# Expert products scattered back to token order, and keys masked one tile at a time

## What was changed

The made rows now lie in token order: each slot's row carries the token's row number and its 6 slot codes (a row grows from 192 to 201 floats), VectorE works out from them where a slot's product belongs, and GpSimd scatters each block of 128 products as soon as `yb` has it (32 indirect DMAs). `made_rows` grows from 4097 to 12288 rows, must be zero where nothing is written, and is read back with plain DMAs of SyncE, two per group. The zeroing transfers stand on SyncE's queue ahead of the first loads of x. In the cross attentions the masked keys are copied tile by tile (128 columns), scores of a tile wait for its own 8 copies, and keys and values change places in PSUM.

```diff
+        row = D + E0 + 8 + 1
@@ memory
-        made_rows = nc.dram_tensor("made_rows", [SLOTS + 1, D], ...)
+        made_rows = nc.dram_tensor("made_rows", [ROWS, D], ...)      # ROWS = T * TOP0 = 12288
-            return a + (0, 2, 1)[m % 3]
+            return a + m % 3
@@ pe_cross
-            mm(bank(b)[:, 0:SW], wm[L.key + "k"], kv, ...)
+            mm(bank(c)[:, 0:SW], wm[L.key + "k"], kv, ...)
-                last = mm(PS[:, c, i * D:(i + 1) * D], ctx2[...], wm[L.key + "v"], ...)
+                last = mm(PS[:, b, i * D:(i + 1) * D], ctx2[...], wm[L.key + "v"], ...)
                         if m == 2:
-                            once(pe, L("ka_ready"), u, s)
+                            tile(pe, L("ka_ready"), u, ST - 1, s)
-            once(pe, L("ka_ready"), u, s)
+            once(pe, L("v_ready"), u, s, per=2)
+            tile(pe, L("ka_ready"), u, 0, s)
                 if t:
                     tile(pe, L("pT_ready"), u, t - 1, s, per=2)
+                    tile(pe, L("ka_ready"), u, t, s)
@@ act_cross
-            for hh in range(HH):
-                dst = kexp[:, s, hh, :, :]...
-                last = act(dst, bank(ba + 1)[:, 0:SW], ...)
-            last.then_inc(L("ka_ready"), 1)
-            yield
+            for t in range(ST):
+                for hh in range(HH):
+                    dst = kexp[:, s, hh, 2 * t:2 * t + 2, :]...
+                    src = bank(ba + 2)[:, t * P:(t + 1) * P]
+                    last = act(dst, src, ...)
+                last.then_inc(L("ka_ready"), 1)
+                if not t:
+                    yield
@@ dve_first, routing
+            V.tensor_copy(tab[:, tl, row - 1], rbase[:, tl])
+            V.tensor_scalar(rbase[:, tl], rbase[:, tl], float(GT * TOP0), None, ALU.add)
-                last = V.max(v8[:, t, :], code[:, t, :])
+                last = V.max(tab[:, t, D + E0:D + E0 + 8], code[:, t, :])
@@ vector, per step of 8 experts
                 d.wait_ge(sem(f"rows_in{c}"), 16)
+                V.tensor_tensor(own[:], xb[:, blocks, D + E0:D + E0 + TOP0], bcast(co["slot"][:, blocks], 2, TOP0), ALU.is_equal)
+                ch(V.tensor_tensor(back[:], xb[:, blocks, row - 1:row]..., bcast(co["kth"], 1, 4), ALU.add))
+                ch(V.tensor_tensor(own[:], own[:], back[:], ALU.mult))
+                ch(V.tensor_reduce(picked[:, blocks], own[:], AX.X, ALU.add))
+                V.tensor_scalar(origin[:, blocks], picked[:, blocks], FAR, None, ALU.add).then_inc(sem("origin_ready"), 1)
@@ sync
-            zv = taken_rows.rearrange("(c p n) w -> c p (n w)", c=2, p=P)
-            for c in range(2):
-                sp.dma_start(zv[c], yrows[:]...).then_inc(sem("zeroed"), 16)
-            sp.dma_start(made_rows[SLOTS:SLOTS + 1, :], yrows[0:1, 0, :]).then_inc(sem("zeroed"), 16)
+            for n, v in ((2, taken_rows[0:SLOTS, 0:3 * D // 2].rearrange("(c p n) w -> c p n w", c=2, p=P)),
+                         (GROUPS, made_rows.rearrange("(c p n) w -> c p n w", c=GROUPS, p=P))):
+                for c in range(n):
+                    sp.dma_start(v[c], yrows[:]...).then_inc(sem("zeroed"), 16)
+            sp.dma_start(taken_rows[:, 3 * D // 2:row].rearrange("(p n) w -> p n w", p=P), yrows[:]...).then_inc(sem("zeroed"), 16)
@@
-                sp.wait_ge(sem("yb_ready"), 4 * c + 4)
-                sp.dma_start(made_v[:, 4 * c:4 * c + 4, :], yb[:, 4 * c:4 * c + 4, :]).then_inc(sem("made"), 16)
+            made_v = made_rows.rearrange("(p n) d -> p n d", p=P)
+            sp.wait_ge(sem("returned"), 16 * PAIRS)
             for g in range(GROUPS):
+                sp.wait_ge(sem("y_used"), 2 * g + 2)
+                for s in range(STREAMS):
+                    sp.dma_start(yrows[:, mine_k, :], made_v[:, (g * GT + ST * s) * TOP0:(g * GT + ST * (s + 1)) * TOP0, :])\
+                      .then_inc(sem(f"y_in{s}"), 16)
@@ gpsimd
-            pool.wait_ge(sem("made"), 16 * 8)
-            for s in range(STREAMS):
-                gather(0, s)
+            for n in range(PAIRS):
+                pool.wait_ge(sem("origin_ready"), n // 4 + 1)
+                pool.wait_ge(sem("yb_ready"), n + 1)
+                G.indirect_dma_start(made_rows, bass.IndirectOffsetOnAxis(origin[:, n:n + 1], 0), yb[:, n, :], None,
+                                     bounds_check=ROWS - 1, oob_is_err=False).then_inc(sem("returned"), 16)
...
-                    if g < GROUPS - 1 and i in (3, 7):
-                        gather(g + 1, i // 4)
```

More of the change, by code:

```diff
@@ L47 @@
 SLOTS = E0 * CAP
+ROWS = T * TOP0
+FAR = 2.0 ** 20
 RING = 4
@@ L57 @@
 ROWB = ["s0v", "x0v", "x0o", "x1v", "x1o", "g1", "b1", "g2", "b2"]
-CONST = {"ident": P, "tri": P, "head": HH, "ebase": E0, "pe": P}
+CONST = {"ident": P, "tri": P, "head": HH, "ebase": E0, "slot": PAIRS, "kth": TOP0, "rbase": GT, "pe": P}
 def alternate(make, beside=None):
@@ L182, in decoder @@
         small = sb("small", [P, 2, GT])
-        tab = sb("tab", [P, GT, D + E0])
+        row = D + E0 + 8 + 1
+        tab = sb("tab", [P, GT, row])
+        rbase = sb("rbase", [P, GT])
         lg = early([GT, E0])
@@ L203, in decoder @@
         skew = big[:, 2 * REL * H:].rearrange("p (t j h) -> p t j h", t=GT, h=H)
-        row = D + E0
         xb_flat = late[:, 0:PAIRS * row]
@@ L215, in decoder @@
         wgt = sb("wgt", [P, PAIRS])
+        own = sb("own", [P, 4, TOP0])
+        back = sb("back", [P, 4, TOP0])
+        picked = sb("picked", [P, PAIRS])
+        origin = sb("origin", [P, PAIRS], U32)
         yrows = sb("yrows", [P, GT * TOP0, D])
@@ L224, in decoder @@
         taken_rows = nc.dram_tensor("taken_rows", [SLOTS, row], F32, kind="Internal").ap()
-        made_rows = nc.dram_tensor("made_rows", [SLOTS + 1, D], F32, kind="Internal").ap()
+        made_rows = nc.dram_tensor("made_rows", [ROWS, D], F32, kind="Internal").ap()
         relbuf_t = nc.dram_tensor("relbuf", [GT, P, REL * H], F32, kind="Internal")
@@ L355, in pe_cross @@
             kv = xT[:, tk] if rel is not None else ctx2[:, SB * s:SB * s + SB, 0, :]
-            mm(bank(b)[:, 0:SW], wm[L.key + "k"], kv, start=True, stop=True).then_inc(L("k_mm"), 1)
+            mm(bank(c)[:, 0:SW], wm[L.key + "k"], kv, start=True, stop=True).then_inc(L("k_mm"), 1)
             mm(bank(a)[:, 0:SW], wm[L.key + "q"], xT[:, tk], start=True, stop=True).then_inc(L("q_mm"), 1)
             for i in range(SB):
-                last = mm(PS[:, c, i * D:(i + 1) * D], ctx2[:, SB * s + i, :, :].rearrange("p j k -> p (j k)"),
+                last = mm(PS[:, b, i * D:(i + 1) * D], ctx2[:, SB * s + i, :, :].rearrange("p j k -> p (j k)"),
                           wm[L.key + "v"], start=True, stop=True)
@@ L392, in weighed_from @@
                     tile(pe, L("o_ready"), u, t - 1, s)
-                else:
-                    once(pe, L("v_ready"), u, s, per=2)
             def scores(t):
@@ L596, in _ @@
             pe.wait_ge(sem("yb_ready"), PAIRS)
-            pe.wait_ge(sem("y_in1"), 16 * TOP0 * ST)
+            pe.wait_ge(sem("y_in1"), 16)
             pe_fill(24)
@@ L637, in act_cross @@
             once(a, L("k_mm"), u, s)
-            for hh in range(HH):
[L639 to L643, removed]
-            last.then_inc(L("ka_ready"), 1)
-            yield
+            for t in range(ST):
+                for hh in range(HH):
+                    dst = kexp[:, s, hh, 2 * t:2 * t + 2, :].rearrange("p b k -> p (b k)")
+                    src = bank(ba + 2)[:, t * P:(t + 1) * P]
+                    if rel is not None:
+                        last = act(dst, src, ACT.Copy, scale=co["head"][:, hh:hh + 1])
+                    else:
+                        last = act(dst, src, ACT.Identity, bias=bk[L.key][:, hh:hh + 1], scale=co["head"][:, hh:hh + 1])
+                last.then_inc(L("ka_ready"), 1)
+                if not t:
+                    yield
             if rel is not None:
@@ L882, in dve_cross @@
                 dst = vexp[hb, SB * s:SB * s + SB, :, DH * j:DH * j + DH]
-                src = PS[hb, bcc, :].rearrange("p (b h j e) -> p b h j e", b=SB, h=HP, j=2)[:, :, :, j, :]
+                src = PS[hb, bb, :].rearrange("p (b h j e) -> p b h j e", b=SB, h=HP, j=2)[:, :, :, j, :]
                 if rel is not None:
@@ L988, in dve_first @@
             for t in range(tl.start, tl.stop):
-                last = V.max(v8[:, t, :], code[:, t, :])
+                last = V.max(tab[:, t, D + E0:D + E0 + 8], code[:, t, :])
             yield from ch.step(last)
-            V.tensor_scalar(dest[:, bass.ds(g * GT + ST * s, ST), :], v8[:, tl, :], 1.0, 0.0, ALU.subtract, ALU.max)\
+            V.tensor_scalar(dest[:, bass.ds(g * GT + ST * s, ST), :], tab[:, tl, D + E0:D + E0 + 8], 1.0, 0.0, ALU.subtract, ALU.max)\
              .then_inc(R0("dest_ready"), 1)
@@ L1002, in dve_second @@
             tl, tk = mine(s)
-            d.wait_ge(sem(f"y_in{s}"), g * (16 * TOP0 * ST) + 16 * TOP0 * ST)
+            d.wait_ge(sem(f"y_in{s}"), g * 16 + 16)
```

(45 more changed lines are left out.)

## What the kernel has to compute

```python
# first layer's experts: E = 64, K = 6, CAP = 64
_, idx = jax.lax.top_k(scores + gate_b, K)
weights = jnp.take_along_axis(scores, idx, axis=1)
flat_e = idx.reshape(-1); order = jnp.argsort(flat_e); se = flat_e[order]
pos = jnp.arange(T * K) - starts[se]
tok = order // K
xb = jnp.zeros((E, CAP, D)).at[se, pos].set(xf[tok], mode='drop')
h = jax.nn.silu(jnp.einsum('ecd,eid->eci', xb, w1)) * jnp.einsum('ecd,eid->eci', xb, w3)
yb = jnp.einsum('eci,edi->ecd', h, w2)
y = jnp.zeros_like(xf).at[tok].add(yb[se, pos] * weights * (pos < CAP))
# cross attention, 16 heads of 8
scores = jnp.einsum('bhqd,bhkd->bhqk', q, k) * scale
out = jnp.einsum('bhqk,bhkd->bhqd', jax.nn.softmax(scores, -1), v)
```

## Where the time went without the edit

| what | value |
|---|---|
| time, median of 3 (lowest, highest) | 1137.3 us (1133.44, 1138.17) |
| profiled execution: time, span | 1138.45 us, 1136.7 us |
| PE, DVE, ACT, POOL busy | 72%, 54%, 33%, 20% |
| granted TensorE clock, mean | 0.869 |
| chain that ended last | PE 51%, DVE 26%, issue 8%, POOL 6%, ACT 5%, DMA 3% |
| POOL indirect DMA, scatter (L1216), x96 | 979 ns each, 0.30 us issue between two |
| POOL indirect DMA, gather (L1225), x96 | 959 ns each, 0.30 us issue between two |
| load of all values (2048 KB), issue to landing | 12.1 us |
| ACT masked key copy, 128x256 with bias (L643), x128 | 605 ns each |

### One profiled run, no edit

One profiled execution on the slowest core, in us unless ns is written; L12 is line 12 of the kernel. 1 busy time (PEld: TensorE's weight loads), 2 busy tenths in 40 slices (PEclk: granted clock), 3 DMA queues, 4 the chain that ended last, 5 costly groups with the idle time before them and its releaser, 6 DMA issues.

```text
span 1136.7 us, 16732 instructions
## 1 busy us (share of the span) xinstructions
PE 813.0 (72%) x5862; PEld 537.5 (47%) x5906; DVE 617.9 (54%) x1846; ACT 373.4 (33%) x722; POOL 230.3 (20%) x260
## 2 busy tenths in 40 slices
PE   3777787785495078666778687578687478697895
PEld 2454554553274045224456536355545356555574
DVE  3556555654010055445657577657568657558565
ACT  2434333251032025421226353126253125363231
POOL 0007253342602513500030500021310000000000
PEclk9999999998797589866789898689898589899698
DMA  6001010001284845670032381013282000042000
GB/s 233 20 1 49 0 38 1 19 1 53 80 256 134 42 153 27 62 206 1 0 18 12 20 226 33 2 12 18 14 198 66 2 1 1 1 148 75 10 1 10
DMA packets 47570, 63.70 MB, mean 56 GB/s; under 512 B 24871, under 2 KB 37782, under 8 KB 46861
## 3 DMA queue, kind: packets, MB, share of 16 engines
q1 hardware_dynamic: 37709, 54.99, 15.4%
q0 software_dynamic: 7680, 6.76, 10.7%
q10 hardware_dynamic: 2112, 1.05, 0.3%
HBM read 39.39 MB, written 32.38 MB: 63 GB/s over the span
## 4 chain that ended last, share of the span: by engine, by line
PE 51%; DVE 26%; issue 8%; POOL 6%; ACT 5%; DMA 3%; DVEq 0%; SPq 0%; POOLq 0%; ACTq 0%
PE PS L539 10%; PE PS L533 8%; PE PS L516 6%; DVE mx L920 4%; DVE work L921 4%; PE PS L415 3%; DVE acc L1051 3%; PE PS L400 3%; PE PS L380 3%; DVE work L918 3%; POOL rstd L1209 2%; PE PS L409 2%; ACT work L657 2%; PE PS L312 2%; PE PS L580 2%
## 5 line engine op out<-in xcount | busy, mean ns | idle before, releaser
L1051 DVE SCALAR_TENSOR_TENSOR acc<-PS,gate,acc 128x128 f32<-128x128 f32 x512 | 143.9, 343 | 132.8 <-PE PS L539 132.7
L539 PEld LDWEIGHTS PS<-late,land 128*128 128x128 f32 x1024 | 146.7, 210 | 105.4 <-issue 104.8
L1209 POOL TENSOR_TENSOR rstd<-ve,half 128x2 f32<-128x2 f32 x64 | 44.1, 703 | 725.1 <-DVE ve L820 725.1
L516 PE MATMUL PS<-warm_b,ones_b 128*128 128x512 bf16 x476 | 149.8, 414 | 54.7 <-DMA yrows<-made_rows,dest 43.1
L539 PE MATMUL PS<-late,land 128*128 128x128 f32 x1024 | 150.5, 295 | 30.5 <-DVE acc L1051 30.5
L533 PE MATMUL PS<-xT,late 128*128 128x512 f32 x256 | 152.9, 683 | 18.9 <-ACT land L718 13.6
L718 ACT ACTIVATE land<-PS 128x512 f32<-128x512 f32 x128 | 77.0, 601 | 131.1 <-PE PS L533 130.8
L1216 POOL DMA_INDIRECT taken_rows<-tab,dest x96 | 94.0, 979 | 90.4 <-DVE dest L991 62.8
L1225 POOL DMA_INDIRECT yrows<-made_rows,dest x96 | 92.0, 959 | 82.4 <-DMA made_rows<-big 54.5
L657 ACT ACTIVATE work<-work 128x1024 f32<-128x1024 f32 x48 | 51.1, 1064 | 144.4 <-DVE work L921 144.4
L516 PEld LDWEIGHTS PS<-warm_b,ones_b 128*128 128x128 bf16 x520 | 49.9, 104 | 90.6 <-issue 71.6
(11 more groups left out here) (166 smaller groups left out, 1103.8 us busy)
## 6 DMA issues: line engine op xcount, KB each, us to landing
relbuf<-big SPq DMA_DIRECT2D x16, 1016.0 KB, 4.6
work<-in_w SPq DMA_DIRECT2D x24, 352.0 KB, 5.0
big<-relbuf SPq DMA_DIRECT2D x32, 256.0 KB, 4.1
ctx<-in_ctxT SPq DMA_DIRECT2D x16, 256.0 KB
taken_rows<-yrows SPq DMA_DIRECT2D x2, 1536.0 KB
late<-taken_rows SPq DMA_DIRECT2D x8, 384.0 KB, 6.7
made_rows<-big SPq DMA_DIRECT2D x8, 256.0 KB, 4.1
late<-in_keys SPq DMA_DIRECT2D x1, 2048.0 KB, 7.5
```

Of the source, the lines that this page charges most:

```text
L516: mm(bank(bk), ones_b[:], warm_b[:], start=True, stop=True)
L539: last = mm(PS[:, output[(e - 1) % n], t * D:(t + 1) * D], he[:, (e - 1) % 2, t * P:(t + 1) * P], values[:, e - 1, :], start=True, stop=True)
L1051: last = V.scalar_tensor_tensor(acc[:, t, :], PS[:, output[(e - 1) % n], t * D:(t + 1) * D], gate[:, t, e - 1:e], acc[:, t, :], ALU.mult, ...
```

## Timing with the edit

Slower: a run takes 2.9% more time than it did.

The changed kernel takes 1171.44 us (median of 4 runs, 1164.49 to 1174.39) where the kernel before takes 1137.52 us: ratio 1.0294, 95% interval 1.0253 to 1.0336, so 2.9% slower, 33.9 us. The profiled execution has a span of 1167.3 us, 30.6 us more than the 1136.7 us of before. I forecast 1151 us.

What follows compares the result with a forecast made beforehand. The prediction took the kernel between its two loops to be bound by GpSimd's indirect DMAs. From 1137.3 us, minus 26 (return), plus 32 (start), plus 8 (key copies), it forecast 1151 us, range 1124 to 1174.

Steps and rivals of the forecast that it cites:

- under 1 us in each of 12 cross attentions, 8 us: Cross attentions: second tile's copies stand before the exponentials, and position products wait for all copies; 8 us lost in all.
- The price of a copy: ScalarE in a cross attention: a biased 128-column copy maybe 0.36 us, 11.5 us for 32, against 7.4 us for 16.
- The direct delay: Cross attentions: second tile's copies between the first tile and the exponentials, charged at under 1 us each.
- The earlier first tile: Cross attentions: first tile ready 0.8 us sooner; in the strongest contrary case this spares TensorE 0.5 us per cross attention.
- the place of the second tile's copies: Cross attentions: these copies now stand between the first tile and the exponentials; part of the 8 us charge.
- The start: Before the first load of x: zeros about 18 us, 36-byte pieces 12, cut rows 2; about 32 us lost.
- The return of the products by scatters instead of gathers: Between the loops: scatters run beside the experts, then plain loads; group 0 there at 374 us, about 26 us won.
- The later groups' gathers ... give nothing back: Gathers for groups after group 0 stood in GpSimd's idle time, so removing them wins nothing.

## Afterwards

### Why the prediction had the direction and not the size

The change came out 33.9 us slower (ratio 1.0294, interval 1.0253 to 1.0336); I had said 13.7 us. **The main cause of the measured loss is the number of masked key copies on ScalarE,** 32 of 128 columns in each cross attention instead of 16 of 256, ahead of the exponentials of the softmax. With the copies put back to 256 columns and everything else of the change left in, the kernel took 1131.2 us, ratio 0.9992 to the kernel before: 3.0%, or 34 us, is theirs. The other parts came out near even.

- *The step that failed: the key copies cost "under 1 us in each of 12 cross attentions, 8 us."* Measured 34 us, 2.8 us per cross attention. The price of a copy was right: 11.5 us estimated for the 32 copies, 8.48 + 2.88 = 11.4 us in the trace, against 7.40 for the 16 of before. The direct delay was right too, in the first cross attention: counted from the first key copy, the first exponential starts at 8.4 us in both kernels, the second at 12.06 us instead of 11.16, 0.9 us later. The earlier first tile buys nothing there. The first stream's scores start 4.7 us after the first key copy in both kernels (44.04 - 39.34 before, 73.30 - 68.61 after), though its own copies, eight of them at 0.36 us, are done after about 2.9 us: TensorE has the value products and its filler products in front. The second stream's scores do start 1.25 us sooner, but the last set of copies stands ahead of its exponential, whose input VectorE had done at 79.34 us and which started at 80.67. Before, ScalarE had been idle for 0.97 and 1.74 us ahead of the two exponentials; that slack is gone.
- *What the charge left out is what such a delay sets off at TensorE.* Ahead of the products behind the two exponentials it now waits 1.60 and 2.21 us, where it waited 0.36 and 1.27. The products behind the second exponential, in the kernel before:

```profile
51.61 1.09 PE L409 MATMUL PS<-cst,work 128*128 128x128 f32 x8 [1.27 <-ACT work L657]
```

  and in the changed kernel:

```profile
81.82 1.80 PE L415 MATMUL PS<-cst,work 128*128 128x128 f32 x8 [2.21 <-ACT work L667]
```

  From 81.80 to 86.00 us the granted clock was 0.59 on average, so TensorE spent most of it at the lower of its two levels, 1.2 GHz; in the same group of the kernel before it was 1.00 throughout. At the end of this attention the delay has grown from 0.9 to 2.6 us, and the whole group takes 68.6 us at a clock of 0.90 instead of 61.7 at 1.00. Three groups of the first loop take 201.7 us, TensorE busy 156.3 us; with whole-width copies in the otherwise changed kernel 192.0 us, busy 149.2 us, for the same matmuls. So 7.1 of these 9.7 us are TensorE busy for longer with the same work. The clock does not follow the copies in every group: in the second it was 0.97 in the changed kernel and 0.95 with whole-width copies. How the 34 us of the whole kernel divide between waiting and clock, no run separates.
- *That ScalarE is busy only a third of the time said nothing here.* The added 41.3 us of ScalarE made 34 us of time. When the kernel before only got 40 us of useless copies at that point, with tiles, waits and banks untouched, it took 1181.5 us, ratio 1.0397: 45 us more. The idle time that could take them up is the one right ahead of the exponentials, in the first cross attention the 0.97 and 1.74 us above.
- *I named the place of the second tile's copies as the harm; mostly it was their number.* With the same 32 copies, but both tiles of a stream copied together, the kernel stayed at 1166.4 us, ratio 1.0319. A group of the second loop fell from 184 to 180.7 us, against 174.3 with whole-width copies. So about 3 of the 9.7 us of such a group hang on the place: TensorE waited 1.05 and 1.40 us for copies between position products, and right behind the second wait a pair of expert products took 2.07 us where the same pair of the kernel before took 1.12, the lower of its two clock levels, 1.2 GHz against 2.4 (granted clock 0.50 from 858.25 to 861.90 us). Over such a group the granted clock was 0.82, against 0.84 with whole-width copies and 0.85 with the copies stream by stream. In the whole run this part can't be told from noise.
- *The start: +32 us forecast, +29.3 us measured*, and with too much for one part and too little for another. With the 6.3 MB of zeros taken out of the way the first key copy moved up by 12 us (18 forecast, with the queue at roughly 330 GB/s); the cut rows and the small pieces are the other 17 us (14 forecast). The transfers of the changed kernel from 0 to 60 us, by slices of 1.5 us:

```profile
GB/s 0 143 428 357 348 335 339 220 214 202 183 226 204 202 212 231 359 434 426 442 418 418 442 434 426 284 69 19 33 43 65 168 257 139 0 0 0 0 0 0
```

  From 10.5 to 24 us the cut rows, 768 bytes at a time, at 183 to 231 GB/s; then the made rows in long lines at 418 to 442; then, from 39 to 46.5 us, the pieces of 36 bytes at 19 to 69. The Trainium skill (DMA: Bandwidth & Descriptors, Specifications) gives 512 bytes as the least transfer for full rate. For the 36-byte pieces the trace agrees, 19 to 69 GB/s; rows of 768 bytes, cut out of a row of 804, ran at half the rate of the long lines in this trace, and the measurement decides.
- *The return of the products by scatters instead of gathers: -26 us forecast, -26.1 us measured, in part by luck.* The last scatter landed at 411.2 us, 12.3 us after the last product (8 forecast), then came 5.89 us of plain loads. From the last product to the rows of group 0 that is 18.6 us, where it had been 41.4 us and I had forecast 14.5: 22.8 us won. The other 3.3 us come from the stage of the experts, which took 47.5 us instead of 50.8; I had not forecast that, and its cause is not traced.
- *"The later groups' gathers ... give nothing back": wrong.* These are the gathers issued in the second loop, during the group before. GpSimd was idle, but their transfers were not harmless. The kernel before without them took 1119.0 us, ratio 0.989 (0.9822 to 0.9959); a wait for the store of a position product fell from 5.78 to 1.53 us and group 0 of the second loop from 169.8 to 160.0 us. In the changed kernel, which has none of these gathers, the same stretch is 156.6 us in spite of its costlier key copies. This miss went the other way and hid a part of the first.

Summed by what the runs show: +29 at the start, -26 at the return, about -10 for the later gathers, and +34 for the key copies make +27 against 33.9 measured. The first three, read from single traces, add up to -7, while the kernel with whole-width copies, which has all three, came out at a ratio of 0.9992, about -1; single runs of one kernel spread over more than 10 us, and the 7 us left are not traced.

The Trainium skill (ScalarE: Activation LUTs, What ACT_TABLE_LOAD costs) puts an activation at 186 ns and 0.833 ns per column, 93 ns more for each pointer operand, and 93 ns of overlap between two in a row. By that 128 columns with scale and bias are an estimated 386 ns and 256 columns 492 ns: halving the width saves a fifth. The traces show 355 ns (8.48 + 2.88 = 11.36 us for 32) and 463 ns (7.40 for 16), which agrees within 10%.

### What to carry to other kernels

Splitting short operations to hand the first part over sooner pays only if the one who waits could start sooner; look at what that engine is doing when the first part is ready, and weigh the fixed cost of the extra operations against the idle time of the engine in that stretch, not against its share of the whole run. An engine that waits a little longer can also come back at a lower clock, so read the granted clock behind the wait before calling a delay small. Transfers in front of the first input cost most of their time here, the many small pieces as well as the megabytes. An engine idle while it issues indirect DMAs does not make those transfers free: look for what else is on the queues when they land.

### What the runs showed of the hardware that I had not expected

- Rows of 768 bytes written at a pitch of 804 bytes moved at 183 to 231 GB/s, long lines from the same tile on the same queue at 418 to 442 GB/s.
- 4096 pieces of 36 bytes held the queue for about 7 us, from 39 to 46.5, less than the 12 that I took.
- 96 useless copies on ScalarE, 40 us spread over 12 cross attentions, cost 45 us: more than their own length, with the mean granted clock at 0.856 in that run's profile and 0.869 in that of the kernel before.
